# One block instead of two, and shared up products in the place of fillers

### What does this kernel compute?

```python
def _L0_xattn_ref(q, encoder_k, encoder_v, encoder_attention_mask, wo_w, wo_b):
    ...
    scores = jnp.einsum('bhqd,bhkd->bhqk', qh, kh) + encoder_attention_mask
    weights = jax.nn.softmax(scores, axis=-1)
    ctx = jnp.einsum('bhqk,bhkd->bhqd', weights, vh)
    ctx = ctx.transpose(0, 2, 1, 3).reshape(q.shape[0], q.shape[1], -1)
    return jax.nn.relu(ctx @ wo_w.T + wo_b)

def _L0_ffn_ref(x, gw, gb, w1, b1, w3, b3, w2, b2, sw1, sb1, sw3, sb3, sw2, sb2):
    ...
    xf = x.reshape(-1, DIM)
    weights, indices = _gate(xf, gw, gb)      # softmax, best 4 of 8 groups, best 4 of 32 experts
    cw = jnp.zeros((T, E), xf.dtype).at[jnp.arange(T)[:, None], indices].add(weights)
    def body(y, p):
        h = jax.nn.silu(xf @ w1e + b1e) * (xf @ w3e + b3e)
        return (y + we[:, None] * (h @ w2e + b2e), None)
    y, _ = jax.lax.scan(body, y0, (w1, b1, w3, b3, w2, b2, cw.T))
    z = jax.nn.silu(xf @ sw1 + sb1) * (xf @ sw3 + sb3) @ sw2 + sb2
    return (y + z).reshape(shape)

x = x + _L0_xattn_ref(_layernorm(x, axis=-1), ctx_1024, ctx_1024, mask_Bx1xSxS2_ff0, ...)
x = x + _L0_ffn_ref(_layernorm(x, axis=-1), ...)
```

### Which lines change?

Both parts go into one Block, so the engines no longer meet between them. The shared expert's up products are cut into parts by a new function, `shared_part`. Their units now run through both column halves of the first 448 tokens (units 0 and 1) before the second 448 (units 2 and 3). Five of the eight parts of units 0 and 1 stand where the five fillers were at the end of attention; the other three stand after the last batch's logits. The transposes of batches 4 to 6 go to banks 4 and 5 instead of 0 and 1, behind a wait for the whole ring. Four tiles of the attention part are allocated last instead of first or in the middle, and the load of the experts' up biases (`b13`), which lies over attention's tiles, waits for the last values product.

```diff
+        def shared_part(u, which, k):
+
+            t, c = u % NSH, u // NSH
+            return nc.tensor.matmul(ps[:, 2 * (u % 2) + which, 0:CT],
+                                    sw13[:, k, t, which * INTER:(which + 1) * INTER],
+                                    xf[:, k, c * CT:(c + 1) * CT], start=(k == 0), stop=(k == DK - 1))
...
                 pe.wait_ge(masked, HPQ * NQ)
-                warm(2, S_BANK)
+                pe.wait_ge(shared_in, 16 * 5)
+                shared_part(0, 0, 0)
+                shared_part(0, 0, 1).then_inc(h1_full, 1)
                 turn_sums(B - 1)
-                warm(2, S_BANK)
+                shared_part(0, 1, 0)
+                shared_part(0, 1, 1).then_inc(h3_full, 1)
                 turn_att(B - 1)
-                warm(1, S_BANK)
+                shared_part(1, 0, 0)
                 project(B - 1)
 
                 pe.wait_ge(xn_ok, B - 1)
+                pe.wait_ge(ring_read, len(UNIT))
                 for k in range(DK):
                     for b in range(PB, B - 1):
-                        ins = nc.tensor.transpose(ps[:, k, ...], normed[:, b, k * P:(k + 1) * P], ident[0:S, 0:S])
+                        ins = nc.tensor.transpose(ps[:, T_BANK + k, ...], normed[:, b, k * P:(k + 1) * P], ident[0:S, 0:S])
...
             @block.sync
             def _(sp):
+                sp.wait_ge(valued, NQ)
                 sp.dma_start(b13[:, :, 0:INTER], ...).then_inc(scale_in, 16)
...
-                pe.wait_ge(shared_in, 16 * 5)
-                for u in range(2):
-                    shared_up(u)
-
+                shared_part(1, 0, 1).then_inc(h1_full, 1)
+                shared_part(1, 1, 0)
+                shared_part(1, 1, 1).then_inc(h3_full, 1)
 
                 pe.wait_ge(sel_ok, 2)
                 rank_and_count(1, ps[0:S, 5, 0:PB * E], ps[:, 6, 0:E]).then_inc(counted, 1)
...
+        block = st.enter_context(nc.Block())
         with ExitStack() as own_tiles:
-            attention(own_tiles.enter_context(nc.Block()), ...)
+            attention(block, ...)
         with ExitStack() as own_tiles:
-            experts(own_tiles.enter_context(nc.Block()), ...)
+            experts(block, ...)
```

More of the change, by code:

```diff
@@ L228, in xattn_moe_kernel @@
         weights_in = sem("weights_in")
+        h1_full = sem("h1_full")
+        h3_full = sem("h3_full")
         lmax_ok = sem("lmax_ok")
@@ L416, in attention @@
             wo_raw = xf[:, :, 0:D]
-            woT = sba("woT", [P, DK, D])
-            wob = sba("wob", [S, D])
             b1r, b3r = xf[0:NE, 0, D:D + P], xf[0:NE, 1, D:D + P]
@@ L424, in attention @@
             qT = sba("qT", [P, 2, DK, 2, S])
-            half = sba("half", [P, 2])
-            exp_first = sba("exp_first", [P, 1])
             z = sba("z", [S, RING, SK])
@@ L434, in attention @@
             prj = sba("prj", [S, D])
+            woT = sba("woT", [P, DK, D])
+            wob = sba("wob", [S, D])
+            half = sba("half", [P, 2])
+            exp_first = sba("exp_first", [P, 1])
             @block.sync
@@ L739, in _ @@
                 pe.wait_ge(masked, HPQ * NQ)
-                warm(2, S_BANK)
+                pe.wait_ge(shared_in, 16 * 5)
+                shared_part(0, 0, 0)
+                shared_part(0, 0, 1).then_inc(h1_full, 1)
                 turn_sums(B - 1)
-                warm(2, S_BANK)
+                shared_part(0, 1, 0)
+                shared_part(0, 1, 1).then_inc(h3_full, 1)
                 turn_att(B - 1)
-                warm(1, S_BANK)
+                shared_part(1, 0, 0)
                 project(B - 1)
                 pe.wait_ge(xn_ok, B - 1)
+                pe.wait_ge(ring_read, len(UNIT))
                 for k in range(DK):
                     for b in range(PB, B - 1):
-                        ins = nc.tensor.transpose(ps[:, k, (b - PB) * S:(b - PB + 1) * S], normed[:, b, k * P:(k + 1) * P], ident[0:S, 0:S])
+                        ins = nc.tensor.transpose(ps[:, T_BANK + k, (b - PB) * S:(b - PB + 1) * S], normed[:, b, k * P:(k + 1) * P], ident[0:S, 0:S])
                     ins.then_inc(xT_full, 1)
@@ L852, in _ @@
                     act.wait_ge(xT_full, k + 1)
-                    nc.scalar.copy(xf[:, k, CT:(B - 1) * S], ps[:, k, 0:(B - 1 - PB) * S]).then_inc(xf_by_act, 1)
+                    nc.scalar.copy(xf[:, k, CT:(B - 1) * S], ps[:, T_BANK + k, 0:(B - 1 - PB) * S]).then_inc(xf_by_act, 1)
                 roots(B - 1, B, 3)
@@ L1026, in xattn_moe_kernel @@
         scale_in = sem("scale_in")
-        h1_full = sem("h1_full")
-        h3_full = sem("h3_full")
         silu_ok = sem("silu_ok")
@@ L1171, in shared_up @@
                 def shared_up(u):
-                    t, c = u // NCH, u % NCH
                     for which, full_, read in ((0, h1_full, silu_ok), (1, h3_full, hs_ok)):
-                        if u >= 2:
-                            pe.wait_ge(read, u - 1)
+                        pe.wait_ge(read, u - 1)
                         for k in range(DK):
-                            ins = nc.tensor.matmul(ps[:, 2 * (u % 2) + which, 0:CT],
-                                                   sw13[:, k, t, which * INTER:(which + 1) * INTER],
-                                                   xf[:, k, c * CT:(c + 1) * CT], start=(k == 0), stop=(k == DK - 1))
+                            ins = shared_part(u, which, k)
                         ins.then_inc(full_, 1)
-                pe.wait_ge(shared_in, 16 * 5)
-                for u in range(2):
-                    shared_up(u)
+                shared_part(1, 0, 1).then_inc(h1_full, 1)
+                shared_part(1, 1, 0)
+                shared_part(1, 1, 1).then_inc(h3_full, 1)
                 pe.wait_ge(sel_ok, 2)
@@ L1295, in _ @@
                     nc.scalar.activation(sil[:, u % 2, :], ps[:, 2 * (u % 2), 0:CT], ACT.Silu,
-                                         bias=b1T[:, u // NCH:u // NCH + 1]).then_inc(silu_ok, 1)
+                                         bias=b1T[:, u % NSH:u % NSH + 1]).then_inc(silu_ok, 1)
                 for c in range(NCH):
@@ L1448, in _ @@
                                                        x2[:, b, :], ALU.mult, ALU.add).then_inc(summed, 1)
+        block = st.enter_context(nc.Block())
         with ExitStack() as own_tiles:
-            attention(own_tiles.enter_context(nc.Block()), lambda n, s, d=F32: own_tiles.enter_context(nc.sbuf_tensor(n, s, d)))
+            attention(block, lambda n, s, d=F32: own_tiles.enter_context(nc.sbuf_tensor(n, s, d)))
         with ExitStack() as own_tiles:
-            experts(own_tiles.enter_context(nc.Block()), lambda n, s, d=F32: own_tiles.enter_context(nc.sbuf_tensor(n, s, d)))
+            experts(block, lambda n, s, d=F32: own_tiles.enter_context(nc.sbuf_tensor(n, s, d)))
 _INS = ["x", "ctx_1024", "mask_Bx1xSxS2_ff0", "L0_xattn_wo_w", "L0_xattn_wo_b", "L0_ffn_gw", "L0_ffn_gb",
```

### What does the profiler show before the change?

How to read it: one execution, slowest core, us unless ns; L and a number is a source line. 1 busy time by engine, 2 the same in 40 slices (tenths; PEclk the granted TensorE clock), 3 DMA queues, 4 the chain that set the end, 5 groups by cost and what they waited for, 6 DMA issues and landing times.

```text
span 331.6 us, 7300 instructions
## 1 busy us (share of the span) xinstructions
PE 296.2 (89%) x2311; PEld 208.0 (63%) x2311; DVE 203.1 (61%) x745; ACT 158.4 (48%) x429; POOL 157.1 (47%) x222
## 2 busy tenths in 40 slices
PE   7898999999999999995689927999999999999696
PEld 3566666666666766763345514777778877876364
DVE  2899775555594789874495031468876666666242
ACT  5565666666666576651411001345556665554001
POOL 7666445353534354417534750065555555555300
PEclk9999999999999999998599985899999999999959
DMA  7999596949791930003593432745555555542795
GB/s 198 219 160 307 141 309 199 306 133 306 220 341 37 334 97 0 2 8 95 179 386 117 129 101 61 96 143 161 159 161 158 161 156 158 153 156 79 213 253 153
DMA packets 56941, 55.92 MB, mean 169 GB/s; under 512 B 19165, under 2 KB 49386, under 8 KB 56394
## 3 DMA queue, kind: packets, MB, share of 16 engines
q1 hardware_dynamic: 52538, 43.94, 49.3%
q0 software_dynamic: 4368, 11.52, 10.4%
HBM read 35.03 MB, written 20.41 MB: 167 GB/s over the span
## 4 chain that ended last, share of the span: by engine, by line
PE 35%; DVE 6%; issue 3%; DMA 3%; DVEq 3%; ACT 1%; SPq 0%
PE ps L1225 16%; PE ps L1240 7%; PE ps L1217 4%; PE ps L1280 3%; DVEq L1392 3%; PE ps L1234 2%; DMA b<-expert_out 2%; PE ps L1267 1%; DVE x L1397 1%; DMA expert_out<-hs,to 1%; DVE hs L1348 1%; ACT xgT L1304 1%; DVE hb L1431 0%; DVE best L289 0%; ACT sg L1314 0%
## 5 line engine op out<-in xcount | busy, mean ns | idle before, releaser
L558 POOL TENSOR_SCALAR z<-z,zmax 112x375 f32<-112x375 f32 x96 | 55.7, 595 | 68.6 <-DVE zmax L906 68.6
L1157 POOL DMA_INDIRECT expert_out<-hs,to x59 | 56.8, 962 | 57.4 <-DVE hs L1403 35.2
L906 DVE CUSTOM_DVE_ANT_0 z<-ps,mask_sb 112x375 f32<-112x375 f32 x128 | 62.4, 544 | 33.7 <-PE ps L668 33.3
L803 ACT ACTIVATE pT<-ps 125x336 f32<-125x336 f32 x128 | 50.8, 448 | 39.1 <-PE ps L618 38.8
L1225 PE MATMUL ps<-w,xgT 128*128 x236 | 64.7, 398 | 3.5 <-ACT xgT L1304 3.5
L618 PE MATMUL ps<-ident,z 112*125 112x112 f32 x384 | 56.6, 283 | 0.2 <-ACT pT L803 0.2
L618 PEld LDWEIGHTS ps<-ident,z 112*125 112x125 f32 x384 | 47.3, 188 | 14.9 <-ACT pT L803 7.3
L1225 PEld LDWEIGHTS ps<-w,xgT 128*128 128x128 f32 x236 | 43.3, 196 | 14.8 <-issue 9.9
L1431 DVE TENSOR_TENSOR hb<-ps,b 128x256 f32<-128x256 f32 x59 | 25.0, 425 | 41.4 <-PE ps L1225 39.2
L402 POOL DMA_INDIRECT expert_rows<-normed,slots x32 | 30.4, 950 | 26.7 <-DVE normed L376 14.9
L1320 ACT COPY hs<-ps 128x128 f32<-128x128 f32 x59 | 15.6, 265 | 46.2 <-PE ps L1234 46.2
(11 more groups left out here) (207 smaller groups left out, 358.2 us busy)
## 6 DMA issues: line engine op xcount, KB each, us to landing
xg<-expert_rows SPq DMA_DIRECT2D x59, 128.0 KB, 2.3
expert_rows<-zero SPq DMA_DIRECT2D x14, 512.0 KB, 9.7
w2s<-in_L_ffn_w SPq DMA_DIRECT2D x2, 2048.0 KB, 9.0
b<-in_L_ffn_b SPq DMA_DIRECT2D x2, 2048.0 KB, 13.2
ctx_sb<-in_ctx SPq DMA_DIRECT2D x8, 336.0 KB
b<-expert_out SPq DMA_DIRECT2D x6, 448.0 KB, 7.2
mask_sb<-in_mask_Bx1xSxS_ff SPq DMA_DIRECT2D x8, 164.1 KB, 2.5
expert_out<-hs,to POOLq DMA_INDIRECT x59, 2.8
```

Source lines behind the costliest of these rows:

```text
L558: pool.tensor_scalar(z[:, n % RING, :], z[:, n % RING, :], -1.0, zmax[:, n % RING:n % RING + 1], ALU.mult, ALU.add).then_inc(by_pool, 1)
L803: nc.scalar.activation(pT[:, n % RING, :], ps[0:KP, T_BANK + at % 2, 0:KT * S], ACT.Exp).then_inc(ring_read, 1)
L906: nc.vector.tensor_tensor_reduce(out=z[:, n % RING, :], in0=ps[0:S, S_BANK + j, 0:SK], in1=mask_sb[:, b % 2, :], scale=-1.0, scalar=BIG, o ...
L1157: pool.indirect_dma_start(ys, bass.IndirectOffsetOnAxis(ap=to[:, j:j + 1], axis=0), y_sb[:, j % 4, :], None).then_inc(y_sent[j % 4], 16)
```

### How fast was the old version?

| what | value |
|---|---|
| median of three runs | 332.6 us (331.38 to 333.27) |
| the profiled execution | 333.38 us, span 331.6 us |
| TensorE (PE) matmul busy | 296.2 us, 89% of the span |
| VectorE (DVE) busy | 203.1 us, 61% |
| ScalarE (ACT) busy | 158.4 us, 48% |
| GpSimd (POOL) busy | 157.1 us, 47% |

### What happened to the run time?

New time over old: 0.993, so faster.

The change took 330.59 us, median of 20 runs (328.04 to 333.39), where the kernel before took 332.62 (20 runs, 330.53 to 335.68). The ratio is 0.993, with a 95% interval from 0.9903 to 0.9956: faster by 0.7%, some 2 us. The profiled execution took 330.78 us.

What follows compares the result with a forecast made beforehand. One chain through VectorE's routing and TensorE's products, not an engine's busy share, was taken to set the end. Terms -5.1 - 0.8 - 0.4 + 2.3 gave -4.0 us, so 328.5 us, range 325.5 to 331.5.

Steps and rivals of the forecast that it cites:

- The meeting: Between attention and the experts: removing the wait of all engines, 159.66 - 154.52 = 5.1 us, all on the chain.
- The small term: From the transposes to the logits, 2.1 us run at the lower clock level: estimated 0.4 us less at full clock.
- The fillers: End of attention: five up products standing in the fillers' places shorten the chain by at most 5 x 0.16 = 0.8 us.
- The 0.16: Saving in us for each filler replaced, from 0.94 us per filler and 0.78 per shared up product.
- The clock given back: TensorE idles over 6 us during VectorE's selection; ranks and eight late products then run slower, 2.3 us on the chain.
- 0.5 was put: Ranks after the new gap: about 0.5 us of the 2.3 us given back, beside 1.8 for the eight products.
- the sum of -4.0 us: Whole chain: -5.1 - 0.8 - 0.4 + 2.3 = -4.0 us.
- The way to a slower kernel: Half clock through all eight late products: 12.5 us, 6.3 more, ranks 0.8 more, down products slow too; about 334 us.
- the 6.26 us of before's late products: Second half's eight up products before the down products: 6.26 us, against 8.05 for the eight right behind the meeting.
- the half clock behind the 5.3 us of idle: At the meeting in the trace of before: TensorE fell to half clock after 5.3 us idle.

### Why the prediction held, and where 2 us of it went

**The main cause.** The change is faster because the engines no longer meet between attention and the experts: TensorE stood idle for 5.3 us there, for 3.0 of them while GpSimd was still scattering rows. With two blocks and all else as in the change the kernel took 336.8 us, against 330.0 with one. With one block, and the products left where they were, it took 328.2 us against 332.0 of before (ratio 0.9871). The other half of the change took part of that back. Five of the first eight products of the shared expert were moved into the attention chain, so TensorE has only three left while VectorE selects experts. It idles 4.9 to 6.6 us there, and in both traces its granted clock falls to half within that idle (0.98 from 158 to 165 us and 0.53 from 165 to 172 in the first). The eight products behind it, called the late products here, take 7.8 to 8.1 us where they take 6.3 at full clock. With six fillers in that idle the kernel took 327.6 us against 330.0 to 330.6 for the change. The 336.8 us with the moved products and the meeting are also more than the 332.0 of before: by themselves the moved products are a loss.

**The direction and the range were right.** 328.5 us was forecast, between 325.5 and 331.5, and 330.6 was measured.

**The meeting, forecast at 5.1 us and 0.4 for the slower transposes and logits behind it: held.** From the end of the last normalise to TensorE's transposes it is 5.14 us before and 0.05 after; from there to the logits 2.11 and 1.54. That is 5.66 us in sum. The small term depends on the clock: with one block and all products behind the logits, and also with the idle filled, the whole way from the normalise to the logits took 1.96 us and not 1.59.

**The fillers, forecast at up to 0.8 us: too large, at 0.53 measured.** Each part in a filler's place saves 0.11 us and not 0.16: the rows shrink from 4.90 to 4.37 us in sum, and the stretch by the same 0.53. The 0.16 came from half of a row of two fillers and an eighth of a row of eight products, which are not alike, as a row gets shorter for each product the more it holds: one filler alone has 1.04 us, two have 1.88 and six 5.31.

**The clock given back, forecast at 2.3 us: held between the first two traces.** From the ranks (the counting of token rows by expert) to the down products it is 8.24 us in the first trace of before and 10.55 in the change, 2.31 more; with the idle filled it is 8.24 again. That the number fits to the hundredth is in part luck: the late products cost 1.88 more and the ranks 0.76 where 0.5 was put, and a wait of 0.36 us for VectorE ahead of the down products went away. The 2.3 us were read from one earlier place in the trace of before, where eight equal products behind an idle took 8.05 us. The Trainium skill says the same under "TensorE: Matmul & The Clock Gate", section "HAM oscillation — how this bites in real kernels": TensorE idle between bursts is throttled again and starts the next burst slowly. The traces agree, at 8.14 against 6.26 us.

**The size failed: 4.0 us were forecast, 2.0 measured.** The failing step is the last one, where the sum of -4.0 us was taken from a median of 332.6 as if all else stood still. In the stretch that was summed, the gain is there: 3.9 us between the first two traces, 4.5 on average. Part of it is lost outside. Averages of the three traces of before (one with other tile places, ratio 0.9994) and the two of the change:

| stretch | before | change | difference |
|---|---|---|---|
| start to the end of attention | 145.7 | 146.8 | +1.1 |
| end of attention to the first expert rows | 52.4 | 47.95 | -4.5 |
| from there to the end of the span | 132.0 | 133.7 | +1.7 |

Neither outer row holds work that the change adds or takes away, and the same program ran the last stretch in 133.9, 130.4 and, with other tile places, 131.7 us. But two timings gave the same 2.0 us between the medians, so it is not all chance of single traces. It isn't the tiles' places. Nor is it the single block: all five traces of kernels made from the change, also that with two blocks, begin the first scores (the first products of attention) at 7.07 us or later, and the three of before at 6.65 to 6.69. TensorE's first two fillers take 3.78 us in all of the five and 3.38 to 3.50 in the three, and the transposes behind them 0.57 to 0.58 against 0.36. From these lengths the full clock comes a little later there; the column of the granted clock reads 1.00 at that point in all of them.

The last stretch splits at GpSimd's last store of an expert block's result:

```profile
309.90 0.96 POOL L1157 DMA_INDIRECT expert_out<-hs,to  x1 [0.30 <-issue]
...
308.41 0.96 POOL L1169 DMA_INDIRECT expert_out<-hs,to  x1 [0.30 <-issue]
```

The first row is of the first trace of before, the second of the change. From the first expert rows to this store it took 112.10 to 112.41 us in the three traces of before and 112.90 to 113.34 in all five of kernels made from the change: 0.7 us more, beyond what the traces of one kernel differ by. The rest, in which the results are read back and added up, took 18.0 to 21.7 us in the three and 19.3 to 22.0 in the five, so its 1.0 us more can be chance. Why the start and the expert blocks are slower, with two blocks as with one, stays open. Not tried one by one were the other parts that all five share: the earlier bias load, the banks of the transposes and the order of the units.

**The way to a slower kernel, forecast at 334 us with half clock through all late products: it did not come.** In both traces of the change the full clock was back before the eight products ended, at 8.14 and 7.78 us rather than 12.5.

**One thing was read too firmly.** The forecast took the 6.26 us of before's late products as what they take there. A second trace of before had 7.96 us, behind 1.18 us of idle only; a third, with other tile places, had 6.26 again. From the ranks to the down products the three took 8.69 us on average and the two of the change 10.36, so 1.7 us were given back by the averages and not 2.3. Part of the price that was charged to the change is paid by the kernel before too, in some executions.

**Where the clock fell at the meeting was read too late.** The forecast put the half clock behind the 5.3 us of idle. In the trace of before it was there from about 154.9 us on, half a microsecond after TensorE's last product ended at 154.37, behind a stretch of small pieces of work:

```profile
154.00:155.00 1.00, 0.37 (x4) 0.26 (x3) 0.49 (x2) 0.00 (x0) 0.84 (x1) 0.93 0.38 118
155.00:156.00 1.00, 0.00 (x0) 0.00 (x0) 0.00 (x0) 0.00 (x0) 0.86 (x1) 0.50 0.38 118
```

In the second trace of before it fell at 158, well into the idle. The use made of it came out all the same, as TensorE had the half clock behind the new idle in both traces of the change.

### What carries over to other kernels?

Taking away a meeting of all engines between two stages is worth the idle time of the engine that the chain needs next: here 5.09 of 5.14 us came back on the chain between the first two traces. Useful work moved into an earlier wait leaves a hole where it was: if that hole is TensorE's and the next burst is on the chain, leave the work there or fill the hole, since a filler that computes nothing was worth 2 to 3 us here. And before a forecast of 1% is taken from one trace, look at how much the untouched stretches differ between two traces of the same kernel.

### What did the runs show of the hardware beyond that?

- The clock fell not only behind long idle times. With one block and all eight products behind the logits, these took 9.23 us in place of 6.26, at a granted clock of 0.67 between 158 and 165 us, though TensorE had then never idled for more than 0.7 us: it had worked in short pieces, transposes of 0.41 us, a wait of 0.43 us for ScalarE's copy, products of 32 columns. In the second trace of before the late products were slow behind 1.18 us of idle: the granted clock was 1.00 from 170 to 171 us, 0.85 in the next microsecond and 0.50 from 172 to 175. Where the slow stretch lies under another engine's chain, as in the first case, it costs nothing.
- The same program at the same instruction got the full clock at different times: in two traces of the change the first scores started at 7.43 us and took 1.60, and at 7.08 and took 0.90. The Trainium skill, "TensorE: Matmul & The Clock Gate", section "What's actually happening", states that the moment depends on a phase that does not start again with the kernel; these two traces agree. The second scores started 1.25 us apart (11.39 and 10.14), and that is about the 1.17 us by which the ends of attention differ (147.40 and 146.23).
- Sending the load of 4 MB of bias 12.5 us earlier made no difference to VectorE: 8.80 and 8.83 us from the logits to the ranks. It is no comparison of a selection with a load and one without. The DMA engines were busy for 0.99 of the time from 162 to 174 us before, and for 0.98 from 150 to 165 in the change, so they were full beside most of the selection in both.
